# Order of loads, projections and filler products in the prologue of an eight-core delta-attention kernel

**Profiler page.** One profiled execution on the slowest core, in us unless ns is written; L12 is line 12 of the kernel. 1 busy time (PEld: TensorE's weight loads), 2 busy tenths in 40 slices (PEclk: granted clock), 3 DMA queues, 4 the chain that ended last, 5 costly groups with the idle time before them and its releaser, 6 DMA issues. The chain is left out here.

```text
span 571.8 us, 26949 instructions; the slowest of 8 cores (563.1 to 571.8 us)
## 1 busy us (share of the span) xinstructions
PE 504.3 (88%) x11568; PEld 420.3 (74%) x11568; DVE 390.4 (68%) x1026; ACT 288.5 (50%) x703; POOL 232.5 (41%) x320
## 2 busy tenths in 40 slices
PE   6978889979897989898899798999888989998995
PEld 5866767768786877776788576777777767787883
DVE  1866868948787879777788687868686864523344
ACT  3732545846555566754555378645455544441110
POOL 3041554426454552454556235454545455310000
PEclk9876999969999999899999999999899998999998
DMA  6994011120212111211121100112010000000000
GB/s 165 280 293 120 3 32 57 30 69 30 68 32 77 32 58 31 67 32 59 39 76 34 58 6 28 59 31 84 8 63 9 18 24 3 3 1 2 0 1 18
DMA packets 23542, 30.03 MB, mean 53 GB/s; under 512 B 4672, under 2 KB 16000, under 8 KB 23424
## 3 DMA queue, kind: packets, MB, share of 16 engines
q1 hardware_dynamic: 23424, 28.31, 16.5%
HBM read 28.04 MB, written 0.26 MB: 50 GB/s over the span
## 5 line engine op out<-in xcount | busy, mean ns | idle before, releaser
L1351 POOL TENSOR_TENSOR ksuf<-ksuf,totals 128x256 f32<-128x256 f32 x96 | 68.3, 712 | 198.3 <-PE bank L430 198.3
L1065 DVE SCALAR_TENSOR_TENSOR conv<-bank,conv_all,conv 128x253 f32<-128x253 f32 (+2 forms) x288 | 124.7, 474 | 9.9 <-ACT conv L793 2.3
L376 PE MATMUL bank<-hT,w_qkv 128*128 128x256 f32 x384 | 105.1, 420 | 2.3 <-issue 2.3
L1112 DVE TENSOR_TENSOR kq<-kq,totals 128x512 f32<-128x512 f32 x96 | 73.5, 766 | 17.9 <-PE bank L430 17.7
L376 PEld LDWEIGHTS bank<-hT,w_qkv 128*128 128x128 f32 x384 | 75.1, 205 | 11.5
L430 PE MATMUL bank<-kq,ksuf 128*32 128x32 f32 (+2 forms) x2944 | 68.3, 207 | 4.6 <-issue 3.9
L430 PEld LDWEIGHTS bank<-kq,ksuf 128*32 128x32 f32 (+1 forms) x2944 | 52.7, 117 | 25.3 <-issue 21.8
L793 ACT ACTIVATE conv<-bank,conv_all 128x256 f32<-128x256 f32 x96 | 40.1, 471 | 48.7 <-PE bank L376 48.1
L483 PE MATMUL bank<-X_low,IP_low 32*32 32x16 f32 x2048 | 31.5, 181 | 16.3 <-issue 11.0
L838 ACT ACTIVATE X_low<-bank 128x64 f32<-128x64 f32 x64 | 14.3, 224 | 61.8 <-PE bank L483 61.6
L449 PE MATMUL bank<-X_low,low 32*32 32x16 f32 x2048 | 31.2, 182 | 15.9 <-issue 7.3
(11 more groups left out here) (158 smaller groups left out, 1019.7 us busy)
## 6 DMA issues: line engine op xcount, KB each, us to landing
w_qkv<-in_w_qkv SPq DMA_DIRECT2D x48, 256.0 KB, 3.9
w_o<-in_wo SPq DMA_DIRECT2D x16, 256.0 KB, 2.8
w<-in_w SPq DMA_DIRECT2D x3, 1024.0 KB, 12.5
g_b<-in_g_b SPq DMA_DIRECT2D x16, 128.0 KB, 2.3
f_b<-in_f_b SPq DMA_DIRECT2D x12, 128.0 KB, 4.1
gate_T<-in_gate SPq DMA_DIRECT2D x1, 704.0 KB, 14.4
up_T<-in_up SPq DMA_DIRECT2D x1, 704.0 KB, 11.0
down_T<-in_down SPq DMA_DIRECT2D x1, 640.0 KB, 10.3
```

The lines of the kernel that those rows point to most:

```text
L376: mm = pe.matmul(PJ[i % 2][:, e * S:(e + 1) * S], w_qkv[:, s % 2, i, k, e * HD:(e + 1) * HD], hT[:, k, :], start=(k == 0), stop=(k == KD - 1))
L1065: op = dve.scalar_tensor_tensor(out=acc, in0=PJ[i % 2][:, e * S:(e + 1) * S - back], scalar=conv_all[:, i, head, TAPS - 1 - back:TAPS - ba ...
L1112: dve.tensor_tensor(view, view, tot.unsqueeze(1).unsqueeze(3).to_broadcast([P, 2, r, m]), ALU.mult).then_inc(kq_up, 1)
L1351: pool.tensor_tensor(view, view, right.unsqueeze(2).to_broadcast([P, right.shape[1], m]), ALU.mult).then_inc(ks_up, 1)
```

**Starting point.**

| | before |
|---|---|
| median of 3 runs | 572.96 us (570.34 to 588.32) |
| the profiled execution: time, span of its slowest core | 573.6 us, 571.8 us |
| spans of the 8 cores | 563.1 to 571.8 us |
| granted TensorE clock, mean of each core | 0.944 to 0.959 |
| busy of the span: PE / VectorE / ScalarE / GpSimd | 88% / 68% / 50% / 41% |
| PE busy and granted clock, 20 to 30 us | 7.42 us, 0.80 |
| PE busy and granted clock, 40 to 50 us | 7.51 us, 0.66 |
| PE busy and granted clock, 60 to 70 us | 8.83 us, 1.00 |

**Computes.**

```python
h = _rmsnorm(x, norm1_w)
q = _short_conv(h @ wq, conv_q).reshape(bsz, seq, H, HD)
k = _short_conv(h @ wk, conv_k).reshape(bsz, seq, H, HD)
v = _short_conv(h @ wv, conv_v).reshape(bsz, seq, H, HD)
g = (h @ f_a @ f_b).reshape(bsz, seq, H, HD) + dt_bias.reshape(H, HD)
g = -jnp.exp(A_log)[:, None] * jax.nn.softplus(g)
beta = jax.nn.sigmoid(h @ b_w)
# per token: St = St * exp(g); St += beta * k (v - k St); o = q St
gate = (h @ g_a @ g_b).reshape(bsz, seq, H, HD)
og = o * jax.nn.sigmoid(gate)
og = og * jax.lax.rsqrt(jnp.mean(og * og, axis=-1, keepdims=True) + EPS)
x = x + (og * onorm_w).reshape(bsz, seq, P) @ wo
x = x + (silu(h2 @ w1) * (h2 @ w3)) @ w2      # h2 = _rmsnorm(x, norm2_w)
```

**Modification.** The load of `f_b` is split: the part for step 0 goes out ahead of `dt_bias`, the rest behind the first weights and `A_log`. Fillers go from 8 to 4 and from 3 to 2 at the start, and from 17 to 9 behind v of step 0. k and q of step 1 are projected behind v of step 0, into `XB` and `XTB` in place of the `PJ` banks, and the taps read them there; the first products of the inverse of step 0 into these banks wait for the taps.

```diff
+    def projected(i, s):
+        return (XB, XTB)[i] if s == 1 and i < 2 else PJ[i % 2]
...
+            sp.dma_start(f_b[:, 0:2 * HD], ins["f_b"][:, 0:2 * HD]).then_inc(first_fb_in, 16)
             sp.dma_start(dt_all[:, :], ins["dt_bias"]).then_inc(decay_in, 16)
+            load_qkv(0, 0)
             sp.dma_start(negA_all[:, :], ins["A_log"].rearrange("(o h) -> o h", o=1).to_broadcast([P, H]) ).then_inc(decay_in, 16)
-            sp.dma_start(f_b[:, :], ins["f_b"][:, 0:GROUP * 2 * HD]).then_inc(first_fb_in, 16)
-            load_qkv(0, 0)
+            sp.dma_start(f_b[:, 2 * HD:], ins["f_b"][:, 2 * HD:GROUP * 2 * HD]).then_inc(next_fb_in, 16)
...
+                if s == 1:
+                    pe.wait_ge(next_fb_in, 16)
...
-                if i == 0:
+                if s == 1 and i < 2:
+                    pe.wait_ge(g_x, GROUP - 2 * i)
+                elif s == 1:
+                    pe.wait_ge(conv_ready[2], s)
+                elif i == 0:
...
-                        mm = pe.matmul(PJ[i % 2][:, e * S:(e + 1) * S], w_qkv[:, s % 2, i, k, e * HD:(e + 1) * HD],
+                        mm = pe.matmul(projected(i, s)[:, e * S:(e + 1) * S], w_qkv[:, s % 2, i, k, e * HD:(e + 1) * HD],
...
             def inverse_x(s):
+                if s == 0:
+                    pe.wait_ge(conv_ready[0], 2)
...
             def inverse_xt(l, s):
+                if l == 1 and s == 0:
+                    pe.wait_ge(conv_ready[1], 2)
...
-            keep_warm(pe, 8, bank[7], ident)
+            keep_warm(pe, 4, bank[7], ident)
             pe.wait_ge(turn_in, 16 * 2)
             pe.wait_ge(h_done, TILES)
...
             low_projection(0, fa)
-            keep_warm(pe, 3, bank[7], ident)
+            keep_warm(pe, 2, bank[7], ident)
             pe.wait_ge(low_copied, 1)
...
             project(2, 0)
-            pe.wait_ge(g_x, GROUP)
-            keep_warm(pe, 5, XB, ident)
-            pe.wait_ge(conv_ready[0], 1)
-            keep_warm(pe, 8, XB, ident)
+            project(0, 1)
+            project(1, 1)
+            keep_warm(pe, 2, AB, ident)
+            pe.wait_ge(conv_ready[1], 1)
+            keep_warm(pe, 3, AB, ident)
             pe.wait_ge(silu_ready[0], 1)
-            keep_warm(pe, 4, XB, ident)
+            keep_warm(pe, 4, AB, ident)
             sums(0)
             pairs_level(0, 0)
-            project(0, 1)
             turn_v(0)
-            project(1, 1)
             pairs_level(1, 0)
```

More of the change, by code:

```diff
@@ L153, in attention @@
     conv_in = sem("conv_in")
-    first_fb_in = sem("first_fb_in")
+    first_fb_in, next_fb_in = sem("first_fb_in"), sem("next_fb_in")
     const_set = sem("const_set")
@@ L792, in last_tap @@
                     head = 2 * s + e
-                    op = act.activation(conv[:, i, e * S:(e + 1) * S], PJ[i % 2][:, e * S:(e + 1) * S], ACT.Copy,
+                    op = act.activation(conv[:, i, e * S:(e + 1) * S], projected(i, s)[:, e * S:(e + 1) * S], ACT.Copy,
                                         scale=conv_all[:, i, head, TAPS - 1:TAPS])
@@ L1064, in taps @@
                         acc = conv[:, i, e * S + back:(e + 1) * S]
-                        op = dve.scalar_tensor_tensor(out=acc, in0=PJ[i % 2][:, e * S:(e + 1) * S - back],
+                        op = dve.scalar_tensor_tensor(out=acc, in0=projected(i, s)[:, e * S:(e + 1) * S - back],
                                                       scalar=conv_all[:, i, head, TAPS - 1 - back:TAPS - back], in1=acc,
```

**After the run.** Change in run time: -0.57%.

| | before | after |
|---|---|---|
| median of 22 runs each | 575.64 us (570.34 to 591.4) | 572.86 us (567.11 to 602.04) |
| ratio after / before, 95% interval | | 0.9943 (0.9915 to 0.9972) |
| profiled execution: time, span of its slowest core | 573.6 us, 571.8 us | 570.78 us, 569.0 us |
| mean span of the 8 cores | 567.7 us | 564.4 us |
| busy of the span: PE / VectorE / ScalarE / GpSimd | 88 / 68 / 50 / 41% | 89 / 69 / 51 / 41% |

The change makes the kernel faster by 0.6%, some 3.3 us.

What follows compares the result with a forecast made beforehand. It took the gain from the prologue to carry through the slots, with the PE 88% busy and no load near its need. Sum: 573.0 - 2.1 (head) - 2.3 (middle) = 568.6 us; stated 568.4 us, range 564.3 to 572.0.

Steps and rivals of the forecast that it cites:

- The wait for the projection of k of step 1: Middle of the prologue, behind the first kq update: VectorE stood 2.30 us; projecting in place of fillers gains 2.3 us.
- The head: Start of the prologue: earlier transposes and no wait for f_b, together 2.6 us, counted as 2.1.
- a reserve: Head: 2.6 us counted as 2.1, as conv taps, A_log and the rest of f_b may become the last wait.
- The term for the fillers: Head: four fillers in place of eight end near 6.4 us, so transposes start about 1.7 us earlier.
- The wait for f_b: Head: first decay product waited 0.89 us for the 512 KB load; a quarter, issued earlier, removes that wait.
- A gain in the prologue shifts all that follows: Slots behind the first 50 us: keep their instructions, PE 88% busy, no load near its need, so gains carry through.
- The clock, counted as nothing: Prologue: granted clock 0.68 from 30 to 40 us, v of step 1 at 3.78 us; no gain counted.
- no recovery between 34 and 42 us: Prologue, 34 to 42 us: with less PE work there the granted clock was expected not to recover; counted as nothing.
- The case that was named as the way to end slower: Head: clock falls already there, three projections lose 5.7 us, about 574.3 us; slower by over 2%: chance 0.02.

**Why the prediction was wrong in its time and right in its direction.**

The main cause of the measured gain, 0.6% or 3.3 us: VectorE no longer waits for k of step 1. That wait was 2.33 us on the mean of the cores, and is gone on all of them; with a shorter head the conv taps of k of step 1 start 4.0 us early, at 33 us. The main reason why not all of it stays: 2.3 us are given back by 65 us, most of it because the PE now runs out of instructions. Up to 65 us this is read from the traces; how far it carries to the end is said under what stays open. With the loads of the weights of step 3 held back until that place was passed, 1.5 us of that returned; with fillers of 256 columns in place of 128 as well, 4.5 us were there at 65 us and the kernel took 0.9881 (0.9834 to 0.9927) of the time before, against 0.9943 (0.9915 to 0.9972) for the change. These two intervals overlap, so the parts are read from the traces.

- **The wait for the projection of k of step 1, forecast as 2.3 us.** Right in mechanism: 2.33 us before, none after. That the size came out so near is in part luck. The row read was of one core with 2.30 us; the cores ranged from 1.24 to 2.98, and with the projections left in their old place the mean was 2.16 us when the head alone was changed and 1.47 when the loads of step 3 alone were held. With the projections moved and the head left as it was, the taps started 3.1 us earlier, with the head alone 1.2. Up to 0.8 us of the 3.1 and 4.0 may be a stretch at a granted clock of 0.81 that only the profile of the kernel before has.
- **The head, forecast as 2.1 us (1.7 for fewer fillers, 0.9 for the load of f_b, less a reserve).** Right in kind, half in size: 1.1 us at the first taps, with the whole change and with the head alone. The term for the fillers was read on a core whose transposes started at 8.07 us; on the mean of the cores they started at 7.44, and with the change at 6.46, 0.98 us earlier, where on most cores they now wait for their rows from VectorE or for a load. Of this 0.59 us was left at the copy of faT, because the products moved forward ran at the lower rate for longer: the product with f_a took 1.24 us on the mean against 1.09, and 1.80 on the slowest core. The trace's clock record begins, at 1.00, by 8.4 us on the three cores where this product took 1.03 us, and at 10.3 on that one. The wait for f_b, 0.65 us on the mean and 0.89 on the core that was read, is gone. What the reserve stood for came true on one core: there the load of the conv taps was last, and VectorE stood 3.48 us for it.
- **A gain in the prologue shifts all that follows, and no load of the later steps is near its need.** This step failed. The data of these loads were in time, but the loads stood in the way of the PE's code. The program of the PE comes in packets of 16 KB, and the packet that holds the products from number 593 on was late: it started only when the PE was at product 530 to 593, against 491 to 498 on all cores once the loads of step 3 were held. The PE, 4 us earlier than before, reached that place first and stood 1.4 to 3.0 us on six of eight cores. On the other two k of step 2 took 3.78 us, at half the clock, and the code was there in time. The Trainium skill, "Runtime: NRT & Kernel Launch", section "Instruction fetch mechanics", says that the sequencer fetches blocks of 16 KiB, 256 instructions, through its own DMA queue and that crossing a boundary is mostly hidden. The trace agrees on the blocks (packets of 16,384 bytes, stops 128 products with their weight loads apart); hidden it is not here.
- **The clock, counted as nothing.** The forecast of no recovery between 34 and 42 us came true; the granted clock there even fell, from 0.88 to 0.68 on the mean of the cores. It had a price of about 1 us that was not counted: v of step 1 took 3.41 us on the mean of the cores (3.09 before), and 2.02 us with wider fillers, which moved the taps of v of step 1 from 3.6 to 4.8 us early. The case that was named as the way to end slower, a fall of the clock already in the head, did not come: the granted clock was 1.00 from 10 to 30 us on all cores.
- **The time.** 568.4 us, with 564.3 to 572.0, was reckoned from 573.0 us, the median of three runs; the terms themselves add up to 568.6. In 22 runs the kernel before takes 575.64 us. The forecast gain of 4.6 us, 0.8%, lies inside the interval of the measured one (0.3 to 0.85%); the time of 572.86 us lies 0.9 us above the range. The step that put it outside is the base, which three runs had 2.7 us too low. The head, 1 us too large, and the give-back, left out, go the same way; they do not add up to the measured gain, because the distance between the kernels grows again behind 65 us.

What stays open: behind 65 us the distance between the two kernels is not constant. On the mean of the cores the change is 1.7 us ahead up to 109 us, 4.4 at 122, 8.2 at 180, 3.0 at 311 and 3.3 at the end. At 117 us the kernel before stops inside a group of products on all cores, 1.84 us on the mean, and the changed one, whose code is cut at other places, does not stop in that group; what makes the other swings is open. Summed over 30 to 500 us, the idle times above 0.4 us inside groups of one line come to 25.9 us a core before and 27.9 after. What speaks for a lead at 65 us passing through is that the time gained grows with it: 1.3 us ahead went with 0.3 and 0.4% (projections alone, head alone), 1.7 with 0.6% (the change), 2.8 with 0.8% (the change with wider fillers), 3.2 with 1.0% (the change with the loads of step 3 held) and 4.5 with 1.2% (both). The intervals overlap, and the kernel before with these loads held does not fit: its one profile is 1.9 us ahead at 65 us, and its time has no gain.

**What to carry to other kernels.**

When a prologue is shortened, look at what else the queues bring there, the program's own code among it: a stop inside a group of equal products, put down to "issue", with one packet on an instruction queue that landed 1.3 to 1.5 us before the engine went on, was code that came late, and a load that is not urgent can be held until it has passed. Project and copy ahead into banks that are idle anyway, where the consumer stood in line behind other work. Read a wait on all cores and not on the slowest alone: this one was 1.24 to 2.98 us. Forecast a ratio, and take the base from as many runs as there will be.

**What the runs showed of the hardware.**

- Code stops (idle time put down to "issue" between two products of one group) are a standing cost in this kernel of 11,542 products: in the eight profiles taken here (the kernel before, the change and six variants) they come to 22 to 30 us on the mean of the cores between 30 and 500 us, counted above 0.4 us each, at places a multiple of about 126 products apart, and taking 26 products out of the program moves which groups they cut.
- The kernel before shows all eight cores at a granted clock of 0.81 from about 18 to 26 or 31 us, a level between the two of 1.2 and 2.4 GHz. Its window of 20 to 26 us:

```profile
20.00:26.00 6.00, 6.00 (x36) 5.55 (x36) 5.57 (x10) 5.24 (x10) 0.00 (x0) 0.81 0.89 252
```

  The seven other profiles have 1.00 or 0.5 there, also the two with the same 17 fillers; three of them (only the head changed, only the projections moved, and the kernel before with the loads of step 3 held) show 0.81 on two to four cores from 521 to 526 us on, in the feed-forward part, nearly to the end. The Trainium skill, "TensorE: Matmul & The Clock Gate", section "Seeing it yourself", tells of a peak-current limiter that takes a whole die to 13/16 of the clock, which is 0.81; the trace agrees in the level and, between 18 and 30 us, in that all cores of a die show it; from 521 us on only some cores of a die do, and no run here shows what sets it off.
